# Gate and up projections as 2x2 block products with seven products each, in an eight-core layer kernel

## The chip, the cores and the metric

The program runs on all 8 cores of one Trainium2 chip. Each core works on its own batch entry of 2048 tokens and shares no data with the others. The metric is the device time in microseconds (us) of the slowest core. The engines of a core are TensorE (PE, matmuls; PEld is its weight load), VectorE (DVE), ScalarE (ACT), GpSimd (POOL) and SyncE (SP, which here only issues DMAs).

## The reference, cut to what matters

With D = 2048 and HID = 5632, for each batch entry x of 2048 tokens:

```
xn = layernorm(x)
s  = attn(xn)                      # K, V, Q projections, a sum over tokens, W_out projection
gate = silu(xn @ ((Wg - 128) * s_gate).T)      # 2048 -> 5632
up   =      xn @ ((Wu - 128) * s_up).T         # 2048 -> 5632
y    = (gate * up) @ ((Wd - 128) * s_down).T   # 5632 -> 2048
out  = x + s * silu(y)
```

Wg, Wu and Wd are int32 tensors with values from 0 to 255.

## The kernel before

All matmuls are bf16 products of a stationary block of 128 x 128 with a moving block of 128 x 512, summed in PSUM. There are eight PSUM banks of 512 float32 columns, `ps[0]` to `ps[7]`. Each engine runs its own list in the order written by hand (`prog_tensor`, `prog_vector`, `prog_scalar`, `prog_gpsimd`, `prog_sync`); the lists meet only at semaphores (`v_` counts on DVE, `a_` on ACT, `t_` on PE, `g_` on POOL, `d_` for DMAs).

The stages follow each other: K and V (L765, L775), Q with the token sum (L807, L789), W_out (L836, with transposes of xn in between at L819), gate and up (L854, L859), down (L870).

**W_out stage.** 64 tiles of 16 matmuls, four column chunks j of 16 token tiles. For each tile DVE copies the transposed xn from PSUM to `xnT` (L583), adds the bias to `xs` (L590) and adds the matmul result (L592, which counts `v_s`). `xs` goes to DRAM (`s_scr`), and its buffer of three is refilled by POOL (L431), rounded by ACT (L723) and transposed by PE.

**Gate and up.** For each of 44 row blocks m of 128 hidden units and each of four token columns n of 512 tokens, PE makes 16 gate matmuls and 16 up matmuls over `xnT`, which lies in SBUF with all 2048 tokens. ACT takes the silu of the gate bank (`sig`), and DVE multiplies up with it (L618). The results of the first 1024 tokens go to `hT` in SBUF, those of the last 1024 go through `hst` to DRAM (`h_scr`). The weights of block m+1 arrive by a DMA of POOL's queue, which turns int32 into bf16 (`load_wf`, L395 and L396). `sub_wf` (L572) takes 128 off them on DVE in two instructions, between two results of block m.

**Down.** 64 tiles t of 44 matmuls: two halves of 1024 tokens, in each four column chunks j, in each eight token tiles. The weights of a chunk are 4 DMAs (`load_wd`, L435) into one of two buffers, and DVE takes 128 off each quarter (`sub_wd`, L604). All eight chunks load their weights. Only two quarters of the first chunk are loaded before the stage begins. The second half's h comes from `h_scr` into the two buffers `hT` at t = 29 and t = 33, as soon as tiles 28 and 32 are done (L339), and is wanted at t = 32 and t = 36. Each tile ends in three DVE operations, one silu and a store (L634, L732, L637, L639, L342).

Of the kernel before, what the change touches and what calls it, by code (L numbers as in the profile page):

```python
# [6 lines left out]
F32 = mybir.dt.float32  # L7
BF16 = mybir.dt.bfloat16
# [16 lines left out]
SEG = 11  # L25

def build_program():
# [21 lines left out]
    h_scr = nc.dram_tensor("h_scr", [2, 128, NHT, 512], BF16, kind="Internal").ap()  # L50
# [54 lines left out]
    RD = Region(D0, LIMIT - D0)
# [23 lines left out]
    RC = Region(C0 + 4 * KB, 20 * KB)
    xs = [RC.al(f"xs{i}", [128, 512], F32) for i in range(3)]  # L130
    xnb = [RC.al(f"xnb{i}", [128, 512], BF16) for i in range(2)]
    x_y = [RC.al(f"x_y{i}", [128, 512], F32) for i in range(3)]
    boB = [RC.al(f"boB{i}", [128, 512], F32) for i in range(2)]
    RD = Region(D0, LIMIT - D0)
# [8 lines left out]
    RB = Region(B0, 88 * KB)
    hT = [RB.al(f"hT{i}", [128, NHT, 512], BF16) for i in range(2)]
    RD = Region(D0, LIMIT - D0)
    wd0 = RD.al("wdB0", [128, NHT, 512], BF16)
    RD = Region(F1_END, LIMIT - F1_END)
    fst = [RD.al(f"fst{i}", [128, 512], F32) for i in range(2)]
    RD = Region(D0 + 22 * KB, 10 * KB)
    sig = [RD.al(f"sig{i}", [128, 512], F32) for i in range(2)]  # L150
    hst = [RD.al(f"hst{i}", [128, 512], BF16) for i in range(3)]
    RA = Region(A0, 64 * KB)
    wd1 = RA.al("wdB1", [128, NHT, 512], BF16)
# [3 lines left out]
    wdB = [wd0, wd1]  # L157
# [23 lines left out]
    d_hs = [sem(f"d_hs{i}") for i in range(3)]  # L181
# [5 lines left out]
    d_hT = [sem("d_hT0"), sem("d_hT1")]  # L187
# [10 lines left out]
    v_wf, t_g, t_u, a_g, v_h = sem("v_wf"), sem("t_g"), sem("t_u"), sem("a_g"), sem("v_h")  # L198
# [10 lines left out]
    def prog_sync(e):  # L209
# [88 lines left out]
        for m in range(NHT):  # L298
            for n in (2, 3):
                c = m * 2 + n - 2  # L300
                e.wait_ge(v_h, m * 4 + n + 1)
                e.dma_start(h_scr[n - 2, :, m, :], hst[c % 3]).then_inc(d_hs[c % 3], 16)

        def load_sd(q):
            if q >= 2:
                e.wait_ge(v_fd, 8 * (q - 1))
            e.dma_start(sdB[q % 2], row(s_d[(q % 4) * 512:(q % 4 + 1) * 512])
                        .broadcast_to([128, 512])).then_inc(d_sd[q % 2], 16)

        def load_xs(t):  # L310
            hh, j, il = t // 32, (t // 8) % 4, t % 8
# [8 lines left out]
        e.wait_ge(t_u, 176)  # L320
        for i in range(3):
            e.wait_ge(d_ss[i], 16 * (22 if i == 0 else 21))
        load_sd(0)
        load_xs(0)
        load_xs(1)
        for i in range(3):
            e.wait_ge(d_hs[i], 16 * (30 if i == 0 else 29))
        for t in range(64):
            hh, j, il = t // 32, (t // 8) % 4, t % 8
# [5 lines left out]
            if t in (29, 33):  # L335
                g = (t - 29) // 4
                e.wait_ge(t_d, 28 + 4 * g)
                for s in range(4):
                    e.dma_start(hT[g][:, s * SEG:(s + 1) * SEG, :],  # L339
                                h_scr[g, :, s * SEG:(s + 1) * SEG, :]).then_inc(d_hT[g], 16)  # L340
            e.wait_ge(v_o, t + 1)
            e.dma_start(out[gi * 128:(gi + 1) * 128, j * 512:(j + 1) * 512],  # L342
                        s_f[t % 3]).then_inc(d_o[t % 3], 16)
        for i in range(3):
            e.wait_ge(d_o[i], 16 * (22 if i == 0 else 21))

    def prog_gpsimd(e):
# [64 lines left out]
        for m in range(3, NKT):  # L412
# [566 lines left out]
```

## Time and profile before

| what | value |
|---|---|
| median of 3 runs | 2915.52 us (2911.16 to 2916.01) |
| the profiled execution | 2927.41 us |
| its slowest core (core 3), first to last instruction | 2925.6 us |
| the other cores | 2885.8 to 2923.1 us |
| PE busy | 2786.9 us (95%) |
| DVE, ACT, POOL busy | 772.1, 416.3, 188.3 us |
| gate and up stage on core 3 | 1032.3 to 2247.9 us |
| down stage on core 3 | 2247.9 to 2925.6 us |
| mean granted TensorE clock of core 3 | 0.983 of full speed |

The profile is of one execution, on the slowest core. A matmul's duration there is from its issue to its last result, and matmuls overlap; the pace is read from the starts of two instructions with a known number of matmuls between them. A timeline row gives the start, the stretch that a run of like instructions takes, and in square brackets how long the engine had been idle and what ended the wait.

### The profile page before, as it was taken

The page shows a single profiled execution, that of the slowest core. Times are in us where ns is not written, and L with a number is a line of the kernel's source. Part 1 is how long each engine was busy: PE and PEld are TensorE (multiplying, and loading weights), DVE is VectorE, ACT ScalarE, POOL GpSimd, SP SyncE. Part 2 cuts the span into 40 slices and gives each one's busy share as a digit, 9 for nine tenths or more (in the row PEclk, how much of TensorE's full clock was granted, in tenths as well). Part 3 has the DMA queues.
Part 4 walks back from the last instruction along what each step waited for, and adds up shares of the span by engine and source line. Part 5 has one row for each costly group of instructions (what it writes and reads, how often), then busy time and mean ns, then how long its engine had stood idle before and what let it go on. Part 6 is the DMA issues. An engine that isn't in the chain of part 4 may idle for free.

```text
span 2925.6 us, 33956 instructions; the slowest of 8 cores (2885.8 to 2925.6 us)
## 1 busy us (share of the span) xinstructions
PE 2786.9 (95%) x13136; PEld 1268.2 (43%) x13136; DVE 772.1 (26%) x1319; ACT 416.3 (14%) x852; POOL 188.3 (6%) x261
## 2 busy tenths in 40 slices
PE   5999899989988999999999999999999899948999
PEld 2544344434443444444444444444444344423444
DVE  4833566001244411111111111111111322302222
ACT  3622232211111101011010110101100000000000
POOL 2410000000111100000000000000000000000000
PEclk9999999999999999999999999999999999979999
DMA  7842622555255421221222222222333777785661
GB/s 185 198 83 43 128 68 66 107 123 112 72 150 146 141 47 38 52 54 39 53 49 44 53 43 48 55 39 52 59 74 61 170 167 169 161 211 172 160 159 65
DMA packets 110800, 286.49 MB, mean 98 GB/s; under 512 B 14257, under 2 KB 37937, under 8 KB 102449
## 3 DMA queue, kind: packets, MB, share of 16 engines
q0 software_dynamic: 23184, 125.87, 25.2%
q1 hardware_dynamic: 87458, 158.46, 17.5%
q8 instruction: 106, 1.74, 0.2%
q14 instruction: 52, 0.43, 0.1%
HBM read 354.56 MB, written 55.58 MB: 140 GB/s over the span
## 4 chain that ended last, share of the span: by engine, by line
PE 80%; DMA 17%; SPq 1%; DVE 1%; issue 1%; POOL 0%; ACT 0%; DVEq 0%; ACTq 0%; POOLq 0%
PE ps L859 21%; PE ps L854 21%; DMA out<-s_f 10%; PE ps L870 9%; PE ps L836 7%; PE ps L775 7%; PE ps L765 7%; PE ps L807 6%; DMA p_t<-p_scr 2%; DMA s_scr<-xs 1%; DMA wvB<-wv 1%; DMA rop<-rope 1%; DMA wdB<-wd 1%; SPq L317 1%; DMA hT<-h_scr 1%; PE ps L789 1%
## 5 line engine op out<-in xcount | busy, mean ns | idle before, releaser
L870 PE MATMUL ps<-wdB,hT 128*128 128x512 bf16 x2816 | 616.0, 382 | 55.9 <-DMA hT<-h_scr 46.6
L854 PE MATMUL ps<-xnT,wgB 128*128 128x512 bf16 x2816 | 636.5, 379 | 0.0
L859 PE MATMUL ps<-xnT,wuB 128*128 128x512 bf16 x2816 | 636.5, 379 | 0.0
L870 PEld LDWEIGHTS ps<-wdB,hT 128*128 128x128 bf16 x2816 | 277.0, 98 | 394.7 <-issue 67.8
L854 PEld LDWEIGHTS ps<-xnT,wgB 128*128 128x128 bf16 x2816 | 275.6, 98 | 332.2
L859 PEld LDWEIGHTS ps<-xnT,wuB 128*128 128x128 bf16 x2816 | 275.5, 98 | 332.3
L729 ACT ACTIVATE sig<-ps,cst_sb 128x512 f32<-128x512 f32 x176 | 120.9, 687 | 1098.5 <-PE ps L854 1098.5
L765 PE MATMUL ps<-wkB,xn2T 128*128 128x512 bf16 x1024 | 237.9, 386 | 19.7 <-DVE kb L496 8.4
L775 PE MATMUL ps<-wvB,xn2T 128*128 128x512 bf16 x1024 | 235.3, 383 | 8.5 <-DMA wvB<-wv 8.5
L836 PE MATMUL ps<-woB,qT 128*128 128x512 bf16 x1024 | 237.5, 386 | 2.3 <-DVE woB L563 1.4
L807 PE MATMUL ps<-xn2T,wqB 128*128 128x512 bf16 x1024 | 222.9, 379 | 0.0
L618 DVE SCALAR_TENSOR_TENSOR hT<-ps,cst_sb,sig 128x512 bf16<-128x512 f32 x88 | 66.1, 751 | 535.5 <-PE ps L859 535.5
L618 DVE SCALAR_TENSOR_TENSOR hst<-ps,cst_sb,sig 128x512 bf16<-128x512 f32 x88 | 66.1, 751 | 493.3 <-PE ps L859 493.3
L765 PEld LDWEIGHTS ps<-wkB,xn2T 128*128 128x128 bf16 x1024 | 100.3, 99 | 142.9 <-issue 29.2
L775 PEld LDWEIGHTS ps<-wvB,xn2T 128*128 128x128 bf16 x1024 | 100.4, 98 | 132.5 <-issue 13.6
L807 PEld LDWEIGHTS ps<-xn2T,wqB 128*128 128x128 bf16 x1024 | 99.7, 98 | 123.0 <-issue 4.4
L836 PEld LDWEIGHTS ps<-woB,qT 128*128 128x128 bf16 x1024 | 99.1, 99 | 113.1 <-issue 10.7
L732 ACT ACTIVATE fst<-fst 128x512 f32<-128x512 f32 x64 | 40.3, 630 | 635.6 <-DVE fst L634 635.6
L634 DVE TENSOR_TENSOR fst<-ps,sdB 128x512 f32<-128x512 f32 x64 | 44.1, 690 | 281.8 <-PE ps L870 281.8
L395 POOL DMA_DIRECT2D wgB<-wg x44 | 23.3, 529 | 1123.6 <-PE ps L859 1123.4
L592 DVE TENSOR_TENSOR xs<-xs,ps 128x512 f32<-128x512 f32 x64 | 44.0, 687 | 123.9 <-PE ps L836 123.7
L500 DVE TENSOR_TENSOR vb<-ps,bkB 128x512 f32<-128x512 f32 x64 | 44.2, 691 | 122.7 <-PE ps L775 122.7
(70 smaller groups left out, 1089.8 us busy)
## 6 DMA issues: line engine op xcount, KB each, us to landing
wdB<-wd POOLq DMA_DIRECT2D x32, 1408.0 KB, 26.8
wgB<-wg POOLq DMA_DIRECT2D x44, 512.0 KB, 5.8
wuB<-wu POOLq DMA_DIRECT2D x44, 512.0 KB, 7.9
x_t<-x SPq DMA_DIRECT2D x16, 1024.0 KB, 8.6
x_y<-x SPq DMA_DIRECT2D x64, 256.0 KB, 3.3
s_scr<-xs SPq DMA_DIRECT2D x64, 256.0 KB, 2.1
s_f<-s_scr SPq DMA_DIRECT2D x64, 256.0 KB, 3.1
x_f<-x SPq DMA_DIRECT2D x64, 256.0 KB, 3.8
```

Source lines behind the costliest of these rows:

```text
L500: e.tensor_tensor(v_, ps[(2 * t + 1) % 4], bias[:, 1, :], ALU.add).then_inc(v_v, 1)
L592: e.tensor_tensor(xs[t % 3], xs[t % 3], ps[t % 4], ALU.add).then_inc(v_s, 1)
L618: e.scalar_tensor_tensor(dst, ps[(2 * g + 1) % 8], suP[:, m:m + 1], sig[g % 2], ALU.mult, ALU.mult).then_inc(v_h, 1)
L634: e.tensor_tensor(fst[t % 2], ps[t % 8], sdB[q % 2], ALU.mult).then_inc(v_fd, 1)
L729: e.activation(sig[g % 2], ps[(2 * g) % 8], AF.Silu, scale=sgP[:, m:m + 1]).then_inc(a_g, 1)
L765: ins = e.matmul(ps[(2 * t) % 4], xn2T[:, k, il * 128:(il + 1) * 128], wkB[slot][:, k, :], start=(k == 0), stop=(k == NKT - 1))
L775: ins = e.matmul(ps[(2 * t + 1) % 4], xn2T[:, k, il * 128:(il + 1) * 128], wvB[slot][:, k, :], start=(k == 0), stop=(k == NKT - 1))
L807: ins = e.matmul(ps[g % 3], wqB[m % 3][:, k, :], xn2T[:, k, n * 512:(n + 1) * 512], start=(k == 0), stop=(k == NKT - 1))
L836: ins = e.matmul(ps[t % 4], qT[:, k, il * 128:(il + 1) * 128], woB[j % 2][:, k, :], start=(k == 0), stop=(k == NKT - 1))
L854: ins = e.matmul(ps[(2 * g) % 8], wgB[m % 2][:, k, :], xnT[:, k, n * 512:(n + 1) * 512], start=(k == 0), stop=(k == NKT - 1))
L859: ins = e.matmul(ps[(2 * g + 1) % 8], wuB[m % 2][:, k, :], xnT[:, k, n * 512:(n + 1) * 512], start=(k == 0), stop=(k == NKT - 1))
L870: ins = e.matmul(ps[t % 8], hT[il // 4][:, k, (il % 4) * 128:(il % 4 + 1) * 128], wdB[q % 2][:, k, :], start=(k == 0), stop=(k == NHT - 1))
```

## The change

Each pair of gate block and up block is now the left matrix of a 2x2 block product. Its rows are gate and up, its columns are the lower and the upper eight of the 16 blocks of 128 input features. The right matrix is xn with the same two feature halves as rows and two token columns of 512 as columns. One such problem (m, p) covers row block m and the 1024 tokens of half p; there are 88. Strassen's scheme makes it out of seven products of 8 matmuls each, in the place of eight.

- PE: 88 x 7 x 8 = 4928 matmuls in the place of 5632. Product j of problem i writes bank (7i + j) mod 8.
- DVE: `weights(m)` takes 128 off both weight blocks, waits for that, and makes five bf16 sums or differences of 128 x 1024. `sums_b(p, ...)` makes five sums or differences of 128 x 4096 of xn for each half, once: those of half 0 in the last W_out chunk, those of half 1 at the start of gate and up. Per problem DVE makes five additions of 128 x 512 out of PSUM and two multiplications that give h.
- ACT: per problem two copies of a bank to SBUF and two silus. POOL: per problem three float32 additions or subtractions of 128 x 512.
- All h goes to DRAM, laid out by token tile, and comes back as eight buffers `hT[0]` to `hT[7]` of one token tile each. Four are loaded while the last two problems run, four after them, and each is loaded again for the second half right after its last use in the first.
- Three quarters of the first down weights are loaded during gate and up, the last one near its end. The second half takes the down chunks in the order 3, 2, 1, 0 and keeps the weights of 3 and 2, so six chunks are loaded and not eight.
- The last two row blocks are taken in the order (42,0), (43,0), (42,1), (43,1).
- The first gate and up weights are loaded at tile 2 of W_out and not during Q. The SBUF layout is new throughout.

```diff
-        for m in range(NHT):
             e.wait_ge(v_wf, m + 1)
-            for n in range(4):
-                ...
-                for k in range(NKT):
-                    ins = e.matmul(ps[(2 * g) % 8], wgB[m % 2][:, k, :], ...)
-                ins.then_inc(t_g, 1)
-                for k in range(NKT):
-                    ins = e.matmul(ps[(2 * g + 1) % 8], wuB[m % 2][:, k, :], ...)
-                ins.then_inc(t_u, 1)
+        def product(i, j, a, b):
+            for k in range(8):
+                ins = e.matmul(bank(i, j), a[:, k, :], b[:, k, :], start=(k == 0), stop=(k == 7))
+            ins.then_inc(t_m, 1)
+        for i, (m, p) in enumerate(PROBLEMS):
+            ...
+            e.wait_ge(v_wf, m + 1)
+            if i == 0:
+                e.wait_ge(v_xt, 64)
+                e.wait_ge(v_s, 64)
+            if i >= 2:
+                e.wait_ge(v_c22, i - 1)
+            ...
+            product(i, 0, u_hi, b_21m11)
+            if i >= 1:
+                e.wait_ge(a_m4, i)
+            product(i, 1, ws[:, 1], b_22)
+            ...   # products 2 to 6 likewise, each behind the release of its bank by problem i-1
+            product(i, 6, ws[:, 3], b_11p12)
```

```diff
-        def sub_wf(m):
+        def weights(m):
             e.wait_ge(d_wf[m % 2], 32 * (m // 2 + 1))
-            for buf in (wgB[m % 2], wuB[m % 2]):
+            g, u, ws = wgB[m % 2], wuB[m % 2], wsB[m % 2]
+            for buf in (g, u):
                 flat = buf.rearrange("p k c -> p (k c)")
                 ins = e.tensor_scalar(flat, flat, -128.0, None, ALU.add)
+            own(ins)
+            for w, (x0, x1, op) in enumerate(((u[:, 0:8], u[:, 8:16], ALU.add),
+                                              (g[:, 0:8], g[:, 8:16], ALU.add),
+                                              (g[:, 0:8], u[:, 8:16], ALU.add),
+                                              (u[:, 0:8], g[:, 0:8], ALU.subtract),
+                                              (g[:, 8:16], u[:, 8:16], ALU.subtract))):
+                ins = e.tensor_tensor(ws[:, w], x0, x1, op)
             ins.then_inc(v_wf, 1)
```

DVE's list for one problem (`own` waits for the instruction it is given):

```diff
+        for i, (m, p) in enumerate(PROBLEMS):
+            e.wait_ge(a_m4, i + 1)
+            e.wait_ge(t_m, 7 * i + 3)
+            ...
+            e.tensor_tensor(c21, m4s, bank(i, 2), ALU.add).then_inc(v_c21, 1)
+            e.wait_ge(a_m5, i + 1)
+            e.wait_ge(t_m, 7 * i + 4)
+            e.tensor_tensor(c12, m5s, bank(i, 3), ALU.add).then_inc(v_c12, 1)
+            if i == 0:
+                for which in range(2, 5):
+                    sums_b(1, which)
+            e.wait_ge(g_m45, i + 1)
+            ...
+            e.wait_ge(t_m, 7 * i + 5)
+            e.tensor_tensor(m145, m45, bank(i, 4), ALU.add).then_inc(v_m145, 1)
+            if p == 1 and m < NHT - 2:
+                weights(m + 1)
+            if (m, p) == (NHT - 2, 0):
+                weights(NHT - 1)
+            e.wait_ge(v_m145, i + 1)
+            e.wait_ge(t_m, 7 * i + 6)
+            e.tensor_tensor(c11, m145, bank(i, 5), ALU.add).then_inc(v_c11, 1)
+            e.wait_ge(t_m, 7 * i + 7)
+            e.wait_ge(v_c11, i + 1)
+            e.tensor_tensor(m145, m145, bank(i, 6), ALU.add).then_inc(v_c22, 1)
+            for half in range(2):
+                ...
+                e.scalar_tensor_tensor(hst[c % 4], (c21, c22)[half], suP[:, m:m + 1], (c11, sig2)[half],
                                        ALU.mult, ALU.mult).then_inc(v_h, 1)
```

POOL and SP:

```diff
+        for i, (m, p) in enumerate(PROBLEMS):
+            if i >= 2 and PROBLEMS[i - 1][1] == 1 and PROBLEMS[i - 1][0] + 2 < NHT:
+                load_wf(PROBLEMS[i - 1][0] + 2)
+            if i in (70, 72, 74):
+                load_wd(0, i // 2 - 34)
+            if i == NPR - 2:
                 load_wd(0, 0)
+            ...
+            e.tensor_tensor(m45, m4s, m5s, ALU.subtract).then_inc(g_m45, 1)
+            ...
+            e.tensor_tensor(c22, c12, c21, ALU.subtract).then_inc(g_dif, 1)
+            ...
+            e.tensor_tensor(c22, c22, m145, ALU.add).then_inc(g_c22, 1)
...
+                e.dma_start(h_scr[4 * n:4 * n + 4, :, m, :].rearrange("t p c -> p t c"),
+                            hst[c % 4].rearrange("p (t c) -> p t c", t=4)).then_inc(d_hs[c % 4], 16)
+            if i == NPR - 3:
+                for b in range(4):
+                    e.wait_ge(d_hs[b], 16 * (NPR - 2) // 2)
+                for il in range(4):
+                    load_hT(il, 0)
...
-            if t in (29, 33):
-                g = (t - 29) // 4
-                e.wait_ge(t_d, 28 + 4 * g)
-                ...
+            if 24 <= t < 32:
+                e.wait_ge(t_d, t + 1)
+                load_hT(il, 1)
```

Down on PE:

```diff
         for t in range(64):
+            if t == 0:
+                e.wait_ge(v_c22, NPR - 1)
+            ...
+            if q in (0, 4):
+                e.wait_ge(d_hT[il], 16 * (1 + q // 4))
+            if t == 0:
+                down(0, (1, 2, 3))
+            elif t == 1:
+                down(1, (1, 2, 3))
+                down(0, (0,))
+                down(1, (0,))
```

## Rows read from the trace of the kernel before

**Rows 1.** The page: busy time of each engine.

```profile
PE 2786.9 (95%) x13136; PEld 1268.2 (43%) x13136; DVE 772.1 (26%) x1319; ACT 416.3 (14%) x852; POOL 188.3 (6%) x261
```

**Rows 2.** Timeline (start us, us) of gate and up; the last row begins down.

```profile
1032.29 3.62 PE L854 MATMUL ps<-xnT,wgB 128*128 128x512 bf16 x16
...
1139.35 3.62 PE L859 MATMUL ps<-xnT,wuB 128*128 128x512 bf16 x16
...
1142.80 3.62 PE L854 MATMUL ps<-xnT,wgB 128*128 128x512 bf16 x16
1143.21 0.75 DVE L618 SCALAR_TENSOR_TENSOR hst<-ps,cst_sb,sig 128x512 bf16<-128x512 f32 x1 [6.16 <-PE ps L859]
...
1157.62 0.68 DVE L572 TENSOR_SCALAR wgB<-wgB 128x2048 bf16<-128x2048 bf16 x1
1158.22 0.69 DVE L572 TENSOR_SCALAR wuB<-wuB 128x2048 bf16<-128x2048 bf16 x1
...
2247.86 19.16 PE L870 MATMUL ps<-wdB,hT 128*128 128x512 bf16 x88
```

**Rows 3.** Windows: busy us of PE, PEld, DVE, ACT, POOL; granted clock, DMA share, GB/s.

```profile
1400.00:1600.00 200.00, 200.00 (x929) 90.66 (x927) 30.46 (x44) 19.92 (x29) 7.38 (x14) 1.00 0.24 47
```

**Rows 4.** Groups of instructions on DVE, POOL and ACT: durations of the nearest forms.

```profile
L583 DVE COPY xnT<-ps 128x512 bf16<-128x512 bf16 x64 | 26.8, 418 | 76.7 <-PE ps L819 76.7
L590 DVE TENSOR_TENSOR xs<-xs,boB 128x512 f32<-128x512 f32 x64 | 44.4, 694 | 0.0
L517 DVE TENSOR_TENSOR rd<-crs 128x256 f32<-128x256 f32 x32 | 13.6, 425 | 5.5 <-DVE crs L513 5.5
L376 POOL TENSOR_TENSOR pst<-kb,vb 128x512 bf16<-128x512 f32 x16 | 20.4, 1275 | 26.9 <-DVE vb L500 26.6
L729 ACT ACTIVATE sig<-ps,cst_sb 128x512 f32<-128x512 f32 x176 | 120.9, 687 | 1098.5 <-PE ps L854 1098.5
```

**Rows 5.** Timeline of the down stage: DVE frees PE, and PE's four waits.

```profile
2267.02 1.63 DVE L604 TENSOR_SCALAR wdB<-wdB 128x5632 bf16<-128x5632 bf16 x1 [18.00 <-DMA wdB<-wd]
...
2268.79 2.53 PE L870 MATMUL ps<-wdB,hT 128*128 128x512 bf16 x11 [1.77 <-DVE wdB L604]
2278.87 285.50 PE L870 MATMUL ps<-wdB,hT 128*128 128x512 bf16 x1309 [7.54 <-DVE wdB L604]
2601.91 39.88 PE L870 MATMUL ps<-wdB,hT 128*128 128x512 bf16 x176 [37.54 <-DMA hT<-h_scr]
2650.82 268.94 PE L870 MATMUL ps<-wdB,hT 128*128 128x512 bf16 x1232 [9.02 <-DMA hT<-h_scr]
```

**Rows 6.** Timeline of PE alone, where it comes back from an idle stretch.

```profile
314.75 5.47 PE L765 MATMUL ps<-wkB,xn2T 128*128 128x512 bf16 x16 [6.34 <-DVE kb L496]
...
325.75 3.61 PE L765 MATMUL ps<-wkB,xn2T 128*128 128x512 bf16 x16 [2.08 <-DVE kb L496]
...
828.00 0.58 PE L819 MATMUL ps<-idtb,xnb 128*128 128x128 bf16 x4 [3.03 <-ACT xnb L723]
828.38 6.38 PE L836 MATMUL ps<-woB,qT 128*128 128x512 bf16 x16
...
900.68 0.38 PE L819 MATMUL ps<-idtb,xnb 128*128 128x128 bf16 x4 [3.03 <-ACT xnb L723]
900.91 3.61 PE L836 MATMUL ps<-woB,qT 128*128 128x512 bf16 x16
```

**Rows 7.** Timeline of W_out: DVE's addition in one tile.

```profile
1006.83 0.69 DVE L592 TENSOR_TENSOR xs<-xs,ps 128x512 f32<-128x512 f32 x1 [2.06 <-PE ps L836]
```

**Rows 8.** DMA issues: KB each, median us to landing.

```profile
wuB<-wu POOLq DMA_DIRECT2D x44, 512.0 KB, 7.9
h_scr<-hst SPq DMA_DIRECT2D x88, 128.0 KB, 2.5
hT<-h_scr SPq DMA_DIRECT2D x8, 1408.0 KB, 16.1
wdB<-wd POOLq DMA_DIRECT2D x32, 1408.0 KB, 26.8
```

More of the change, by code:

```diff
@@ L25 @@
 SEG = 11
+J_OF = (0, 1, 2, 3, 3, 2, 1, 0)
+LOAD_OF = (0, 1, 2, 3, 3, 2, 4, 5)
+SLOT_OF = (0, 1, 0, 1, 1, 0)
+PROBLEMS = tuple((m, p) for m in range(NHT - 2) for p in range(2)) + tuple(
+    (m, p) for p in range(2) for m in (NHT - 2, NHT - 1))
+NPR = len(PROBLEMS)
+WD0_SEGS = (1, 2, 3, 0)
 def build_program():
@@ L130, in build_program @@
[L130 to L134, printed above, removed]
+    RA = at(0, 12)
+    wqB = [RA.al(f"wqB{i}", [128, NKT, 128], BF16) for i in range(3)]
+    RA = at(12, 10)
+    p_t = [RA.al(f"p_t{i}", [128, PCOL], BF16) for i in range(2)]
+    RA = at(12, 10)
+    a_row = RA.al("a_row", [1, D], F32)
@@ L143, in build_program @@
[L143 to L153, printed above, removed]
+        wsB.append(RD.al(f"wsB{i}", [128, 5, 8, 128], BF16))
@@ new lines, in build_program @@
+    RD = at(188, 16)
+    m4s = RD.al("m4s", [128, 512], F32)
+    m5s = RD.al("m5s", [128, 512], F32)
+    m45 = RD.al("m45", [128, 512], F32)
+    c21 = RD.al("c21", [128, 512], F32)
+    c12 = RD.al("c12", [128, 512], F32)
+    m145 = RD.al("m145", [128, 512], F32)
+    c22 = RD.al("c22", [128, 512], F32)
+    c11 = RD.al("c11", [128, 512], F32)
+    RD = at(89, 6)
+    hst = [RD.al(f"hst{i}", [128, 512], BF16) for i in range(4)]
+    sig2 = RD.al("sig2", [128, 512], F32)
+    RA = at(0, 44)
@@ L154, in build_program @@
+    hT = [RA.al(f"hT{i}", [128, NHT, 128], BF16) for i in range(4)]
+    wd0 = at(45, 44).al("wdB0", [128, NHT, 512], BF16)
+    RA = at(89, 44)
+    hT += [RA.al(f"hT{i}", [128, NHT, 128], BF16) for i in range(4, 8)]
+    wd1 = at(133, 44).al("wdB1", [128, NHT, 512], BF16)
+    wdB = [wd0, wd1]
+    RA = at(177, 28.5)
+    fst = [RA.al(f"fst{i}", [128, 512], F32) for i in range(2)]
     sdB = [RA.al(f"sdB{i}", [128, 512], F32) for i in range(2)]
@@ L180, in build_program @@
     d_wf = [sem("d_wf0"), sem("d_wf1")]
-    d_hs = [sem(f"d_hs{i}") for i in range(3)]
+    d_hs = [sem(f"d_hs{i}") for i in range(4)]
     d_wd = [[sem(f"d_wd{i}_{s}") for s in range(4)] for i in range(2)]
@@ L186, in build_program @@
     d_o = [sem(f"d_o{i}") for i in range(3)]
-    d_hT = [sem("d_hT0"), sem("d_hT1")]
+    d_hT = [sem(f"d_hT{i}") for i in range(8)]
     v_eps, v_bn, v_mv = sem("v_eps"), sem("v_bn"), sem("v_mv")
@@ L625, in prog_vector, with sub_wd @@
-        sub_wd(0, 2)
-        sub_wd(0, 3)
+                if j == 3 and 8 <= il < 13:
+                    sums_b(0, il - 8)
+                if t == 61:
+                    weights(0)
+        def sub_wd(n, s):
+            slot = SLOT_OF[n]
+            e.wait_ge(d_wd[slot][s], 16 * (1, 1, 2, 2, 3, 3)[n])
+            flat = wdB[slot][:, s * SEG:(s + 1) * SEG, :].rearrange("p k c -> p (k c)")
+            e.tensor_scalar(flat, flat, -128.0, None, ALU.add).then_inc(v_wd, 1)
+        sums_b(1, 0)
@@ L872, in down @@
-            if segs[-1] == 3:
+                    ins = e.matmul(ps[t % 8], hT[il][:, k, :], wdB[SLOT_OF[n]][:, k, :],
+                                   start=(k == order[0] * SEG), stop=(k == order[3] * SEG + SEG - 1))
+            if segs[-1] == order[3]:
                 ins.then_inc(t_d, 1)
         for t in range(64):
-            if t < 8:
-                if t < 4:
-                    e.wait_ge(v_h, 173 + t // 2)
-                    down(t, (0, 1))
-                    if t == 3:
-                        for u in range(4):
-                            down(u, (2, 3))
-                else:
-                    e.wait_ge(v_h, 173 + t // 2)
-                    down(t, (0, 1, 2, 3))
-            else:
-                if t in (32, 36):
-                    e.wait_ge(d_hT[(t - 32) // 4], 64)
+            q, il = t // 8, t % 8
```

272 lines of the change are left out of this document (157 added, 115 removed).

## The prediction

> **What bounds the kernel now.** I read the page first: PE is busy 95% of the span, no other engine above 26% [rows 1]. The timeline of gate and up gives PE's pace: 16 matmuls start 3.45 us before the next 16, 215.8 ns each [rows 2]. The window within that stage has PE busy for all of its 200 us, at a granted clock of 1.00 [rows 3]. The stage from 1032.29 to 2247.86 is 1215.6 us [rows 2], and 5632 x 0.2158 = 1215.4. So PE sets this stage alone, and every matmul removed is worth 215.8 ns, if the others still keep ahead of it. DVE waits long there (6.16 us before a result) [rows 2].
>
> The down stage's 2816 matmuls are 607.7 us at that pace. The timeline of PE in it shows four waits [rows 5]: 1.77 and 7.54 us for the first chunk's weights, 37.54 and 9.02 us for the second half's h. Behind three of them PE is also slow: 1309 matmuls in 285.5 us and not 282.6, 176 in 39.9 and not 38.1, 1232 in 268.9 and not 266.0, together 7.5 us.
>
> **Matmuls.** 704 fewer: 704 x 0.2158 = -151.9 us. A product of 8 takes P = 1.726 us, a problem 7P = 12.08 us.
>
> **Is another engine late inside a problem?** DVE starts 0.41 us after PE has moved on [rows 2]. Without `weights`, a problem costs DVE five additions at 0.69 and two multiplications at 0.75, 5.0 us; ACT four at about 0.69, 2.8 us; POOL three at 1.28, 3.8 us [rows 2, 4]. All are below 12.08. Eight banks and seven products mean that the bank of product j is wanted again eight products later, 7P after its end, and the longest release is a copy or an addition. `m45` on POOL is ready at about 2P + 0.41 + 0.69 + 1.4 = 6.0 us and wanted at 5P = 8.6. The last chain (m145, c22 on POOL, the second h) ends about 3.4 us into the next problem, whose first DVE operation is wanted at 3P = 5.2. These cost nothing; were that cover gone, each microsecond would be paid 88 times.
>
> **`weights` is not covered.** It stands behind m145 of the odd problem and PE waits for it before the very next problem. From that problem's start: product 4 is done at 5P = 8.63; DVE begins m145 at 9.04. Two DVE instructions with no wait between them start one 0.60 us after the other though each takes 0.68 [rows 2], so 0.08 less than its duration. The weights begin at 9.65. Two subtractions are 0.60 + 0.68, the wait for the second about 0.17, to 11.10. Then five bf16 additions of 128 x 1024. No row shows one. Float32 additions of 256 and 512 columns take 425 and 694 ns [rows 4]: one column in 1.05 ns and 156 ns besides. One column a cycle gives 1.23 us for 1024, two a cycle 0.69. The bf16 copy of 512 columns takes 418 ns and so moves two [rows 4]; I take two: 4 x 0.61 + 0.69 = 3.13, to 14.23. PE starts 0.14 us behind DVE's end [rows 5], at 14.37, against 12.08: **2.29 us of stall for 43 of the 44 blocks, +98.5 us**. With one column a cycle it would be 2.67 more each. The nearest row of the same operation (float32, 694 ns) speaks for one, the nearest row of the same type (the copy) for two.
>
> The Trainium skill (VectorE: DVE Perf Modes, The perf-mode tier table) has `tensor_tensor` on bf16 in SBUF at twice its float32 rate: the sum below by it, 115 us more by the operation's own row. No run here has shown it yet.
>
> **Start of the stage.** DVE idles 2.06 us per W_out tile [rows 7]. Five `sums_b` of 4096 columns cost 4096/2 columns, 2.3 us, plus 0.17: 0.4 too much per tile, 2.0 us in all. `weights(0)` (4.6 us) after tile 61 leaves the last addition about 2.5 us late. PE now waits for this last addition (0.27 + 0.69 + 0.14 = 1.1 us). Together +3.6 us. The five sums of half 1 (12 us) delay problem 0's results, but the last sum is made some 17 us after W_out's end and wanted at 19: nothing. At one column a cycle these would cost some 20 us.
>
> **The late block.** `weights(43)` stands in problem 84, where POOL issues its load. POOL gets there 2.8 us in, the second DMA is issued 0.8 later and lands after 7.9 [rows 8], at 11.5 against 9.65: +1.8 us. All other weight loads have a whole problem more.
>
> **h through DRAM.** 176 stores in the place of 88, each of 512 pieces of 256 bytes and not 128 of 1024. A store takes 2.5 us now [rows 8]; by pieces it would be 10. Four buffers give two problems, 24 us, and DMA is busy 24% in this stage [rows 3]. Nothing, with cover down to a store of 24 us; behind that DVE would wait with the second h and PE one product later. SP's queue holds only these stores.
>
> **Into down.** Call the last product's end E. h of half 0 is complete at about E - 18, and four loads of 1.44 MB in one go took 16.1 us (median of the landings) [rows 8]: they are there at E - 2. Three quarters of the weights have been there for long; the fourth is wanted after 66 matmuls, at E + 14, and DVE is through by E + 5. PE has four tiles of 9.5 us, to E + 38. `hT[4]` to `hT[7]` are issued at about E + 6, in competition with four weight DMAs (26.8 us [rows 8]); wanted at E + 38, 47, 57 and 66, second weights at E + 76. No stall; if the two add up one behind the other, some 45 us, still none. So 9.3 us of waits go.
>
> **Second half.** Each `hT` is loaded eight tiles (76 us) before its use and no weight load is due from tile 24 to tile 40. The 46.6 us go, and with them the slow stretches: in all 46.6 + 9.3 + 7.5 = -63.4 us.
>
> **The sum**, against the profiled execution: 2927.4 - 151.9 + 98.5 + 3.6 + 1.8 - 63.4 = 2816.0 us. The median of the runs is 11.9 us lower. If that is a shorter wait for h, the wait is gone anyway and 2816 stands; if it is anything else, 2804. I take **2812 us**, 3.5% below 2915.5.
>
> **The rivals.**
> - *The clock falls at every stall* [rows 6]: up to 80 us more, 2892; at a third of them 2840. For it: 10 of 16 at 3.03 us, and the stall comes 43 times. Against it: none after 2.08. The Trainium skill (TensorE: Matmul & The Clock Gate, A second HAM failure mode) tells of a kernel whose short idle times between groups of matmuls made the clock swing; the rows at 3.03 agree, that at 2.08 does not. Chance 0.15.
> - *The bf16 additions run one column a cycle* (slower). Place: `weights`, stall 4.96 us. 43 x 2.67 = 115, start of the stage 20: 2947, above the time before. At 4.96 us the clock would fall as after 6.34, another 80: 3027. It decides from 103/43 = 2.4 us more per block than I have, 4.7 us in all. For it: the float32 additions. Against it: the copy at 418 ns. Chance 0.12.
> - *Down is not freed*: loads of h and weights hold each other up as at tile 32, where PE waited 37.54 us [rows 5]; 15 to 60 us more, 2827 to 2872. Chance 0.08.
> - *The stall is hidden, or half of it*: DVE is early or the additions faster. 2714 to 2763. Chance 0.04.
> - *POOL is in the way of `weights`*: its subtraction c12 - c21 ends at about 9.4 us, 0.2 before `weights` begins [rows 2, 4]. If it is later and the two engines hold each other up, each block loses up to 1.28 us: 55 us, 2867. Chance 0.04. The Trainium skill (SBUF — State Buffer, Who interferes with whom) has such instructions block each other entirely; no row here shows it.
>
> **How the numbers follow.** My forecast has 0.57, with a range of its own of 2795 to 2835 (0.4 us either way on each stall is 17 us; 2804 from the median). The range for 8 in 10 takes in the clock case and most of the down case: 2785 to 2900. A change of under 0.2% can't be told from none here. Slower: the additions' case, 0.12. Same: 0.02, from several of the dearer cases together. Faster: the rest, 0.86.
>
> **What the changed profile would show.** Gate and up from start to end about 1168 us; PE waiting on DVE's `weights` 42 to 43 times for 2.1 us each; the new additions at 0.69 us; the granted clock 1.00 in that stage; no wait for `hT` over 1 us; 16 matmuls never slower than 3.6 us but at the start. Wrong if these additions take 1.2 us, if matmuls of 427 ns pace stand behind each stall, or if PE waits at products 1 to 6.

## The result and the profile after

The changed kernel takes 2875.8 and 2877.3 us; the kernel before takes 2911.2 to 2916.0. The ratio is 0.987 (0.9853 to 0.9887), so the change makes the kernel 1.3% faster where 3.5% was forecast. The profiled execution took 2875.79 us, its slowest core 2874.2 us. Some executions are slower by some per cent, with one die or both at a lower granted clock; only undisturbed executions and cores are compared here.

The stages of that core against those of the core shown before:

| stage | before | after | difference | forecast |
|---|---|---|---|---|
| up to the start of gate and up | 1032.3 | 1036.4 | +4.1 | +3.6 |
| gate and up | 1215.6 | 1204.7 | -10.9 | -51.6 |
| down | 677.7 | 633.1 | -44.6 | -63.4 |
| span | 2925.6 | 2874.2 | -51.4 | -111.4 |

The page of after: PE's busy line, the costliest wait, and two DMA rows (KB each, median us to landing).

```profile
PE 2668.0 (93%) x12184; PEld 1205.9 (42%) x12432; DVE 1255.4 (44%) x1981; ACT 527.3 (18%) x1028; POOL 540.0 (19%) x517
...
L956 PE MATMUL ps<-xnT,wuB 128*128 128x512 bf16 x691 | 198.6, 436 | 96.8 <-DVE wsB L645 91.1
...
wuB<-wu POOLq DMA_DIRECT2D x44, 512.0 KB, 8.8
h_scr<-hst SPq DMA_DIRECT2D x176, 128.0 KB, 7.2
```

Against [rows 1], DVE has gone from 772 to 1255 us of work and POOL from 188 to 540. PE's wait for the sums that `weights` makes has 91.1 us.

PE alone in the timeline of after, core 0 (it answers to [rows 2, 5]):

```profile
1036.42 3.43 PE L956 MATMUL ps<-xnT,wuB 128*128 128x512 bf16 x8 [4.77 <-DVE xs L665]
1039.69 3.62 PE L956 MATMUL ps<-xnT,wsB 128*128 128x512 bf16 x16
...
1067.19 3.15 PE L956 MATMUL ps<-xnT,wuB 128*128 128x512 bf16 x7 [4.89 <-DVE wsB L645]
...
1503.86 1.89 PE L956 MATMUL ps<-xnT,wuB 128*128 128x512 bf16 x8 [2.00 <-DVE wsB L645]
1505.58 3.62 PE L956 MATMUL ps<-xnT,wsB 128*128 128x512 bf16 x16
...
1530.19 2.71 PE L956 MATMUL ps<-xnT,wuB 128*128 128x512 bf16 x8 [2.00 <-DVE wsB L645]
1532.70 4.52 PE L956 MATMUL ps<-xnT,wsB 128*128 128x512 bf16 x15
...
2241.14 38.15 PE L1003 MATMUL ps<-wdB,hT 128*128 128x512 bf16 x172
2285.11 11.50 PE L1003 MATMUL ps<-wdB,hT 128*128 128x512 bf16 x43 [5.82 <-DMA hT<-h_scr]
2306.15 562.02 PE L1003 MATMUL ps<-wdB,hT 128*128 128x512 bf16 x2544 [9.54 <-DMA hT<-h_scr]
```

The stall is shown as 2.00 us both at 1503.86 and at 1530.19 (it costs 2.17, since the last matmul's end is shown 0.17 after its issue slot), but what follows differs. After the first, eight matmuls take 1.72 us to the next row. After the second they take 2.51. PE's weight loads show the pace there:

```profile
1531.42 0.15 PEld L956 LDWEIGHTS ps<-xnT,wuB 128*128 128x128 bf16 x1 [0.27 <-issue]
...
1531.85 0.15 PEld L956 LDWEIGHTS ps<-xnT,wuB 128*128 128x128 bf16 x1 [0.28 <-issue]
```

They are 0.43 us apart, which is 1.2 GHz, the lower of the two levels of the granted clock, against 0.216 at 2.4 GHz. So a block takes either 26.34 us from stall to stall or 28.02. On core 0, 23 of the 41 ordinary blocks have the 1.68 us more; over all cores it stands behind 187 of some 333 stalls (56%). On core 0 it also stands behind PE's wait at the start of the stage, the stall of the first block and that of the late block: 26 times 1.68 us is 43.7 us. The windows give the granted clock, 1.00 in [rows 3] (busy us of PE, PEld, DVE, ACT, POOL; clock, DMA share, GB/s):

```profile
1400.00:1600.00 200.00, 184.84 (x809) 81.92 (x825) 108.54 (x153) 38.37 (x58) 65.84 (x59) 0.97 0.33 62
...
2241.00:2254.00 13.00, 12.89 (x60) 5.87 (x61) 3.64 (x4) 0.19 (x1) 1.64 (x1) 1.00 0.87 302
2254.00:2306.00 52.00, 36.63 (x159) 15.95 (x159) 4.66 (x7) 1.89 (x3) 2.16 (x4) 0.87 0.97 208
```

The last two lie at the start of down, where the DMA engines are busy 87% and 97% of the time. The timeline of SP, POOL and DVE there:

```profile
2231.58 2.33 SPq L330 DMA_DIRECT2D hT<-h_scr  x4
...
2242.91 6.62 SPq L336 DMA_DIRECT2D h_scr<-hst  x2
...
2254.54 0.57 POOL L471 DMA_DIRECT2D wdB<-wd  x1 [10.59 <-DMA h_scr<-hst]
...
2255.41 0.43 SPq L330 DMA_DIRECT2D hT<-h_scr  x1
...
2257.84 2.11 SPq L330 DMA_DIRECT2D hT<-h_scr  x3
...
2272.22 0.69 DVE L738 TENSOR_TENSOR s_f<-s_f,x_f 128x512 f32<-128x512 f32 x1 [9.88 <-DMA x_f<-x]
```

E, the end of the last product, is 2241.14. The first four loads of h are issued at E - 9.6 and not E - 18. The last two stores stand behind them: they land 10.7 and 5.6 us after issue, the last at about E + 13. Only then do four weight DMAs and `hT[4]` to `hT[7]` start, all together. `hT[4]` lands 30 us after its issue and `hT[5]` 48, against 16.1 in [rows 8]; PE waits 5.82 and 9.54 us for them, and then nothing more to the end.

### The profile page after: what moved, and what is told of

Read it like the earlier page. It is cut to its first block, busy times and chain, and to the rows that moved or that the text cites. A ratio compares the mean times of both kernels' runs of the same rounds, so it can differ in the third digit from the quotient of the medians.

```text
span 2874.2 us, 36357 instructions; the slowest of 8 cores (2854.3 to 2874.2 us)
## 1 busy us (share of the span) xinstructions
PE 2668.0 (93%) x12184; PEld 1205.9 (42%) x12432; DVE 1255.4 (44%) x1981; ACT 527.3 (18%) x1028; POOL 540.0 (19%) x517
## 3 DMA queue, kind: packets, MB, share of 16 engines
q1 hardware_dynamic: 168866, 181.53, 21.4%
## 4 chain that ended last, share of the span: by engine, by line
PE 81%; DVE 7%; DMA 7%; issue 3%; SPq 0%; POOL 0%; ACT 0%; DVEq 0%; ACTq 0%; POOLq 0%
PE ps L956 33%; PE ps L1003 19%; PE ps L919 7%; PE ps L887 7%; PE ps L877 7%; PE ps L948 6%; DVE wsB L645 4%; DMA hT<-h_scr 2%; DMA wvB<-wv 1%; DMA s_scr<-xs 1%; DVE wgB L638 1%; DMA rop<-rope 1%; DVE wuB L638 1%; DMA p_t<-p_scr 1%; PE ps L901 1%
## 5 line engine op out<-in xcount | busy, mean ns | idle before, releaser
L1003 PE MATMUL ps<-wdB,hT 128*128 128x512 bf16 x2759 | 608.7, 380 | 18.4 <-DMA hT<-h_scr 15.4
L956 PE MATMUL ps<-sumB,wsB 128*128 128x512 bf16 x2071 | 467.6, 379 | 2.2
L956 PE MATMUL ps<-xnT,wsB 128*128 128x512 bf16 x1379 | 326.6, 388 | 1.7 <-issue 0.2
L956 PEld LDWEIGHTS ps<-sumB,wsB 128*128 128x128 bf16 x2112 | 206.7, 98 | 249.1
L956 PE MATMUL ps<-xnT,wuB 128*128 128x512 bf16 x691 | 198.6, 436 | 96.8 <-DVE wsB L645 91.1
L956 PEld LDWEIGHTS ps<-xnT,wsB 128*128 128x128 bf16 x1408 | 142.4, 101 | 181.5 <-issue 27.4
L498 POOL TENSOR_TENSOR c<-c,m 128x512 f32<-128x512 f32 x88 | 128.3, 1458 | 446.5 <-DVE m L711 446.5
L956 PE MATMUL ps<-xnT,wgB 128*128 128x512 bf16 x689 | 164.9, 379 | 0.8
L956 PEld LDWEIGHTS ps<-xnT,wuB 128*128 128x128 bf16 x704 | 71.9, 106 | 206.0 <-issue 146.7
L495 POOL TENSOR_TENSOR c<-c,c 128x512 f32<-128x512 f32 x88 | 113.9, 1294 | 195.1 <-DVE c L693 195.1
L690 DVE TENSOR_TENSOR c<-m4s,ps 128x512 f32<-128x512 f32 x88 | 60.5, 687 | 198.2 <-PE ps L956 198.2
```

Source lines behind the costliest of these rows:

```text
L495: e.tensor_tensor(c22, c12, c21, ALU.subtract).then_inc(g_dif, 1)
L498: e.tensor_tensor(c22, c22, m145, ALU.add).then_inc(g_c22, 1)
L690: e.tensor_tensor(c21, m4s, bank(i, 2), ALU.add).then_inc(v_c21, 1)
L956: ins = e.matmul(bank(i, j), a[:, k, :], b[:, k, :], start=(k == 0), stop=(k == 7))
L1003: ins = e.matmul(ps[t % 8], hT[il][:, k, :], wdB[SLOT_OF[n]][:, k, :], start=(k == order[0] * SEG), stop=(k == order[3] * SEG + SEG - 1))
```

## The experiments on the clock

**spread.** The parts of `weights(m+1)` go between DVE's results, for row blocks 2 to 42: part 0 is the two subtractions and the first two sums, parts 1 to 3 are one sum each.

```diff
+            early = p == 1 and 1 <= m < NHT - 2
+            if early:
+                weights(m + 1, 0)
             e.wait_ge(a_m4, i + 1)
...
             e.tensor_tensor(c21, m4s, bank(i, 2), ALU.add).then_inc(v_c21, 1)
+            if early:
+                weights(m + 1, 1)
...
             e.tensor_tensor(c12, m5s, bank(i, 3), ALU.add).then_inc(v_c12, 1)
+            if early:
+                weights(m + 1, 2)
...
             e.tensor_tensor(m145, m45, bank(i, 4), ALU.add).then_inc(v_m145, 1)
-            if p == 1 and m < NHT - 2:
+            if early:
+                weights(m + 1, 3)
+            elif p == 1 and m < NHT - 2:
                 weights(m + 1)
```

> The changed kernel with the seven instructions of weights(m+1) no longer in one piece behind m145 of the odd problem, but the two subtractions and two additions ahead of c21 and one addition each behind c21, c12 and m145 of the same problem (blocks 2 to 42; the first and the last block as before). Theory A (the stretches at 1.2 GHz are caused by the 2.17 us stalls): 41 stalls of 2.17 us go, 89 us, and with them some 24 slow stretches of 1.7 us, 40 us; about 2747 us, granted clock 1.00 in gate and up. Rival B (the clock falls because of the schedule of seven short products or the load on the chip, not of the stall): only the 89 us go, 2787 us, with the slow stretches still there. Rival C (DVE has no room before c21 and the delay comes back at a later product): above 2800 us, with waits of PE on c21 or c12.

Measured: 2749.9 to 2751.0 us, ratio to before 0.9386 (0.9302 to 0.947). PE on core 4:

```profile
1516.60 1.89 PE L969 MATMUL ps<-xnT,wuB 128*128 128x512 bf16 x8
...
1523.51 5.34 PE L969 MATMUL ps<-sumB,wsB 128*128 128x512 bf16 x24
1528.69 1.89 PE L969 MATMUL ps<-xnT,wuB 128*128 128x512 bf16 x8
```

Problems follow each other in 12.09 us (1516.60 to 1528.69), which is 56 x 0.2158, with no stall and no stretch at the lower level; the window from 1400 to 1600 has a granted clock of 1.00. The kernel is 126 us faster than after, and all of it lies in this stage: it takes 1076.7 to 1079.4 us on the eight cores, for 1202.0 to 1206.0 in after. The stalls taken away (41 of 2.17 us) are 89 us of it. The other 37 us are the lower clock behind them. So the clock's price comes with the stalls, and both go together.

**bstall_b.** The kernel before, with `sub_wf` behind the last result of the block and not behind its second, so that PE stalls though no product is Strassen's.

```diff
-                if n == 1 and m + 1 < NHT:
+                if n == 3 and m + 1 < NHT:
                     sub_wf(m + 1)
```

> The kernel before, with its subtraction of 128 from the weights of block m+1 moved behind the last result of block m, so that PE waits once per block: 0.41 + 0.67 + 1.29 + 0.14 = 2.5 us, shown as 2.3 us idle, 43 times, 108 us. Theory A (an idle stretch of this length once per some 27 us is enough for the clock to fall in a good part of the cases, whatever the matmuls belong to): slow stretches of about 1.7 us behind half of the stalls or more, 42 us or more; about 3065 us. Rival B (the clock loss belongs to the products of the changed kernel): 3022 us, granted clock 1.00 in gate and up.

Measured: 3052.95 us (one run). Two stalls on core 5:

```profile
1525.62 3.61 PE L854 MATMUL ps<-xnT,wgB 128*128 128x512 bf16 x16 [2.46 <-DVE wuB L572]
...
1555.87 5.29 PE L854 MATMUL ps<-xnT,wgB 128*128 128x512 bf16 x16 [2.46 <-DVE wuB L572]
```

The second is followed by 1.68 us of loss, as in after, but this happens behind only some 99 of 334 stalls (30%) though each is longer; half or more had been expected. The loss doesn't need the seven products, and the length alone doesn't decide it.

**dose28 and dose16.** The stall made longer and shorter. dose28 makes the fifth sum twice, one behind the other; dose16 takes 128 off the gate block ahead of c21.

```diff
                 ins = e.tensor_tensor(ws[:, w], x0, x1, op)
+            own(ins)
+            ins = e.tensor_tensor(ws[:, w], x0, x1, op)
             ins.then_inc(v_wf, 1)
```

```diff
+            if early:
+                subs(m + 1, (wgB,))
             e.wait_ge(a_m4, i + 1)
```

> The changed kernel with the last sum of weights made twice, with a wait between: the stall is 2.17 + 0.77 = 2.94 us, shown as 2.8 idle, 42 times, +32 us. Theory A (the longer the idle stretch, the more of the stalls are followed by a slow stretch): over 80% of the stalls and not 56%, 2876 + 32 + 17 or more = 2925 us. Rival B (what counts is when the stall comes, not its length in this range): a share of 30 to 60% as at 2.17 and 2.63 us, 2890 to 2910 us.

> The changed kernel with the subtraction for the gate weights moved ahead of c21 of the odd problem, so that the stall is 2.17 - 0.60 = 1.57 us, shown as 1.4 idle. Slow stretches followed 56% of the stalls of 2.17 us, 30% of those of 2.63 us (in the kernel before) and 14% of those of 2.94 us, so length alone does not set the share. Theory A (what counts is when the stalls come, but one of 1.57 us is too short at any time): share below 5%, 2876 - 41 x 0.6 - 40 = 2811 us, granted clock 1.00 in gate and up. Rival B (timing alone counts also here): a share of 10% or more, 2818 us or more.

Measured: dose28 2880.4 us and dose16 2822.1 us (one run each). Core 5 of dose28, then core 5 of dose16:

```profile
1288.54 3.20 PE L958 MATMUL ps<-xnT,wuB 128*128 128x512 bf16 x8 [2.80 <-DVE wsB L647]
...
1507.00 3.19 PE L958 MATMUL ps<-xnT,wuB 128*128 128x512 bf16 x8 [2.80 <-DVE wsB L647]
...
1535.44 1.89 PE L958 MATMUL ps<-xnT,wuB 128*128 128x512 bf16 x8 [2.80 <-DVE wsB L647]
...
1725.36 3.24 PE L958 MATMUL ps<-xnT,wuB 128*128 128x512 bf16 x8 [2.80 <-DVE wsB L647]
```

```profile
1514.59 1.89 PE L965 MATMUL ps<-xnT,wuB 128*128 128x512 bf16 x8 [1.40 <-DVE wsB L649]
...
1540.33 1.89 PE L965 MATMUL ps<-xnT,wuB 128*128 128x512 bf16 x8 [1.40 <-DVE wsB L649]
```

| stall as shown | kernel | stalls with the lower clock behind them |
|---|---|---|
| 1.40 us | dose16 | 0 of about 320 |
| 2.00 us | after | 187 of 333 |
| 2.46 us | bstall_b | 99 of 334 |
| 2.8 us | dose28 | 45 of 330 |

The stall of 1.40 us costs only itself. Of the three longer ones the share falls as the stall grows, so a stall of 2.80 us in dose28 costs the kernel hardly more than one of 2.00 in after: 34 us more of stalls and some 30 less of lost clock. It is not that longer stalls are safe: in after the first block's stall, shown as 4.9 us, has the lower clock behind it on all eight cores.

Which stalls are hit is not a matter of chance either. The three rows of dose28 that take 3.2 us are the only ones from 1288 to 1726, and each is eight stalls behind the one before; on the other cores too it is mostly one in eight. In bstall_b it is every third or fourth, in after nearly every second, seldom with two in a row that are spared. So within one kernel the loss comes back in a regular rhythm of the stalls. The four kernels differ in how the stalls lie in time as well as in their length (a block takes 30.2 us in bstall_b, 26.3 in after, 27.1 in dose28), and no run changes one without the other. What sets the rhythm stays open. Neither expectation held for dose28: a longer stall doesn't lose more at each, and 14% is below the 30 to 60% of the rival.

## The experiments on the down stage

**brev.** The kernel before, with only the order of the down chunks of the change: six weight loads and not eight, h still loaded at t = 29 and 33.

```diff
+J_OF = (0, 1, 2, 3, 3, 2, 1, 0)
+LOAD_OF = (0, 1, 2, 3, 3, 2, 4, 5)
+SLOT_OF = (0, 1, 0, 1, 1, 0)
...
-        for q in range(1, 8):
+        for q in range(1, 6):
             if q >= 2:
-                e.wait_ge(t_d, 8 * (q - 1))
+                e.wait_ge(t_d, (8, 16, 40, 48)[q - 2])
```

> The kernel before with one part of the change alone: the second half takes the down chunks in the order 3, 2, 1, 0 and keeps the weights of 3 and 2, so that six chunks are loaded; h of the second half is still loaded at tiles 28 and 32 into the two big buffers. Theory A (the 46.6 us of waits for h came from sharing the DMA engines with the weights of chunk 4): four loads land within 14 us, wanted 28 us later, no wait; 2915 - 46.6 - 4.7 = 2864 us. Rival B (they came from loading h only four tiles ahead): waits of more than 10 us stay.

Measured: 2873.2 and 2876.0 us, ratio 0.9861 (0.9834 to 0.9888). Core 4:

```profile
2266.55 3.97 PE L876 MATMUL ps<-wdB,hT 128*128 128x512 bf16 x11 [3.96 <-DVE wdB L608]
2275.57 24.65 PE L876 MATMUL ps<-wdB,hT 128*128 128x512 bf16 x104 [5.04 <-DVE wdB L608]
```

These 9.0 us for the first weights are left; PE doesn't wait for h at all, so the 37.54 and 9.02 of [rows 5] are gone. The order of the chunks alone is worth as much as the whole change (0.9861 against 0.987). The seven products, with their stalls, the clock behind them and the waits for h at the start of down, add nothing to it that can be measured.

**hfirst.** In after, the second chunk's weights wait until `hT[7]`, the last one, is there.

```diff
         for n in range(1, 6):
+            if n == 1:
+                e.wait_ge(d_hT[7], 16)
```

> The changed kernel, with POOL waiting for hT[7] to be there before it issues the loads of the second down weights. Theory A (h of tiles 4 to 7 is late, 5.8 and 9.5 us, because its loads share the DMA engines with the four weight loads): the 15.4 us of waits and 3.8 us of slow matmuls behind them go, about 2857 us; the loads of h land within 16 us of issue. Rival B (the loads are late because the last stores of h take 9 us each and are issued late): the waits stay above 5 us, no gain over 8 us. Rival C (the weights are then late themselves): a wait of PE on wdB at tile 8, time as it was.

Measured: 2899.1 to 2904.1 us, ratio 0.993 (0.9879 to 0.998): by the times some 25 us slower than after, though the intervals of the two ratios just meet. Core 4:

```profile
2341.08 3.92 PE L1005 MATMUL ps<-wdB,hT 128*128 128x512 bf16 x11 [18.15 <-DVE wdB L682]
2362.44 4.85 PE L1005 MATMUL ps<-wdB,hT 128*128 128x512 bf16 x11 [17.45 <-DVE wdB L682]
```

The waits for h are gone: `hT` lands 10.5 to 21.4 us after its issue. In their place PE waits 35.9 us at tile 8 for DVE's subtractions on the second weights.

**both.** spread and hfirst together.

> Both edits above at once. They act in different stages and should add: 2747 - 19 = 2728 us if both of my theories hold, 2768 us if the slow stretches stay, 2747 us if only h first is of no use.

Measured: 2773.5 to 2774.5 us, ratio 0.9467 (0.9306 to 0.9629): 24 us behind spread, clear of the scatter of the runs, as hfirst is 25 behind after. PE waits 37.5 us for `wdB`. The two effects add.

**early and best.** `hT[4]` to `hT[6]` are placed over buffers free at E and issued there, ahead of the last stores; the second weights wait for `hT[6]` and not for the stores. best has spread's sums too, and `weights(0)` in six pieces from tile 49.

```diff
         for i, (m, p) in enumerate(PROBLEMS):
+            if i == NPR - 1:
+                e.wait_ge(t_m, 7 * NPR)
+                for il in range(4, 7):
+                    load_hT(il, 0)
```

> The changed kernel with three edits at the start of down: hT[7] and not hT[4] lies over the buffers of the last stores; the loads of hT[4] to hT[6] are issued as soon as the last product is done, ahead of the last stores; the second down weights are issued when hT[6] is there, with no wait for the stores. Theory A (the DMA engines are the limit between the last product E and tile 8, and the changed kernel leaves them idle for 13 us while it waits for stores that take 9 us): h lands at about E + 12, the weights from then to E + 40, both waits of PE go; 2876 - 15.4 - 3.8 = about 2857 us. Rival B (the load of weights is late again, as with the kernel that only held the weights back): a wait of PE on wdB at tile 8, 2870 us or more.

> The kernel with the sums of weights spread over the odd problem, with the three edits at the start of down, and with weights(0) made in six pieces behind tiles 49 to 54 of W_out instead of in one piece behind tile 61. If the parts add: 2750 - 19 - 5 (the last addition of W_out is not late any more, and the slow matmuls behind that wait go) = 2726 us. If down is not freed, 2745 us.

Measured: early 2901.2 to 2905.1 us, 0.995 (0.9925 to 0.9975); best 2768.7 to 2776.0, 0.9507 (0.9483 to 0.9532). Again 34 us of waits for `wdB`, and 7.4 and 4.3 for the last `hT`. DVE on core 4 of best shows why. Its list holds each subtraction (L685) behind a token tile's last additions, and these wait for loads of 256 KB:

```profile
2160.78 0.69 DVE L750 TENSOR_TENSOR s_f<-s_f,fst 128x512 f32<-128x512 f32 x1 [9.00 <-DMA s_f<-s_scr]
2170.38 0.69 DVE L752 TENSOR_TENSOR s_f<-s_f,x_f 128x512 f32<-128x512 f32 x1 [8.90 <-DMA x_f<-x]
...
2214.09 0.69 DVE L750 TENSOR_TENSOR s_f<-s_f,fst 128x512 f32<-128x512 f32 x1 [14.16 <-DMA s_f<-s_scr]
...
2224.28 1.62 DVE L685 TENSOR_SCALAR wdB<-wdB 128x5632 bf16<-128x5632 bf16 x1
```

The weights themselves had landed some 28 us after their issue at 2136 to 2138, so by 2166. The small loads of `s_f` and `x_f` behind them took up to 44 us (3.2 and 3.9 in the median of the whole run), and DVE came to the third subtraction only at 2224.28.

**hfirst_sub.** hfirst, with the four subtractions of the second weights ahead of all tile results.

```diff
         sub_wd(0, 0)
+        for s in range(4):
+            sub_wd(1, s)
...
-            if 3 <= il < 7 and q in (0, 1, 2):
+            if 3 <= il < 7 and q in (1, 2):
```

> The kernel that issues the second down weights only when hT[7] is there, with one edit more: DVE takes 128 off the four quarters of these weights before it begins with the results of the tiles, and not behind tiles 3 to 6. In the kernel without it PE waited 35.9 us in three waits for these subtractions. Theory A (the weights themselves had landed 27 us after their issue; DVE came late to them since its tile results, which stand in front in its list, waited for the small loads of s and x that were queued behind the weight DMAs): those waits fall from 35.9 to below 5 us, 2900 - 35 - 4 = about 2862 us. Rival B (the weights landed late, the DMA engines are the limit): the waits stay at 20 us or more, 2890 us or more.

Measured: 2911.5 us (one run). No wait at tile 8 any more, but 38.5 us for `wdB` at tile 16:

```profile
2362.91 40.73 PE L1007 MATMUL ps<-wdB,hT 128*128 128x512 bf16 x173 [4.11 <-DVE fst L737]
...
2435.52 4.66 PE L1007 MATMUL ps<-wdB,hT 128*128 128x512 bf16 x11 [21.92 <-DVE wdB L682]
```

DVE had waited 27.00 us for a load of `s_f` that SP issued only at 2337.76 and that landed at 2356: SP issues it behind a store of `out`, which landed 14.7 us after its issue at 2322.91, right behind the next four weight DMAs of 2321. PE's 4.11 us at tile 12 are this lateness too: DVE frees its PSUM bank late. The stall has moved by one chunk.

**early3 and best3.** early and best with those subtractions first, the second weights issued at E, and the small loads issued before the wait for the stores; `hT[7]` goes last.

```diff
         load_sd(0)
         load_xs(0)
-        load_hT(4, 0)
         load_xs(1)
+        for b in range(4):
+            e.wait_ge(d_hs[b], 16 * NPR // 2)
+        load_hT(7, 0)
```

> The changed kernel with the loads of hT[4] to hT[6] and of the second down weights both issued as soon as the last product is done (none waits for the stores of h), hT[7] over the buffers of the stores and loaded last, and the subtractions of the second weights ahead of the tile results on DVE. Theory A: all of it lands by about E + 50, no wait of PE over 1 us in down; 2876 - 19 = 2857 us. Rival B (h lands late again in competition with the weights, as in the changed kernel): waits for hT of 5 us or more, 2865 to 2880 us.

> The same edits at the start of down, with the sums of weights spread over the odd problem and weights(0) spread over tiles 49 to 54 of W_out. If the parts add: 2750 - 19 - 5 = 2726 us. If h is late in competition with the weights: 2735 to 2745 us.

Measured: early3 2880.7 to 2884.3 us, 0.9864 (0.9842 to 0.9886); best3 2752.0 to 2761.3, 0.9441 (0.9409 to 0.9472). best3, core 2:

```profile
2166.94 88.00 PE L1018 MATMUL ps<-wdB,hT 128*128 128x512 bf16 x399 [2.88 <-DMA hT<-h_scr]
...
2278.43 1.86 PE L1018 MATMUL ps<-wdB,hT 128*128 128x512 bf16 x4 [17.22 <-DVE wdB L684]
```

2.9 us for h, and 29.4 for `wdB`, again at tile 16. None of the four arrangements beats that of after, which loads h and weights at once and pays 15.4 us; early3 and best3 come level with it by the ratio (0.9864 to 0.987, 0.9441 to 0.9386, the intervals overlap) and are no faster by the time. The fastest kernel measured is spread, with 2750 us against 2915.

## Why the prediction was wrong

- **Matmuls** and **their pace: right.** 4928 x 0.2158 = 1063.5 us is in the stage's 1204.7.
- **`weights` is not covered: right.** 2.00 us of idle time in the view and 2.17 of stall, forecast 2.1 and 2.29. The bf16 additions take 682 to 692 ns (forecast 0.69), so the rival with one column a cycle is out. With the first block (5.06 us, as the sums of half 1 had made DVE late, which was charged at nothing) and the late block (3.5, forecast 4.1) the stalls are 97.6 us, forecast 100.3. That the two lie so close is in part luck: the 41 ordinary stalls were 0.12 us shorter each (-4.9 us), the first one 2.8 us longer. The 1168 us given for the stage among the signs is a slip, its own terms make 1164.
- **Another engine late inside a problem: right.** PE waits for none at products 1 to 6.
- **The clock behind such a stall, "so I charge nothing": wrong, and this is the largest miss.** 1204.7 - 1063.5 - 97.6 = 43.6 us, the 26 stretches of 1.68. The one row at 2.08 us of idle time [rows 6] was taken as the answer for 43 stalls, though at 3.03 the trace had both outcomes. Six of 16 without a loss at 3.03 should have told that one such row settles nothing. The rival "the clock falls at every stall" named the mechanism and, at a third of its price, 2840; the loss came to 44 of its 80 us. spread, with the stalls gone, dose16, with shorter ones, and bstall_b, with stalls and no Strassen product, show it. The Trainium skill (TensorE: Matmul & The Clock Gate, A second HAM failure mode) tells of a kernel in which short idle times between groups of matmuls let the clock fall and rise again, and throughput is lost between the bursts although the median matmul shows the full rate. The rows at 1503.86 and 1530.19 agree: of two like stalls, the second has matmuls at 1.2 GHz behind it.
- **Start of the stage: right** (+4.1 for +3.6).
- **Into down, "No stall": wrong, by 18.8 us of the stage** (15.4 of waits, 3.4 of slow matmuls behind them: 44 in 11.50 us and 2596 in 562.02). The step placed the first h loads at E - 18 and the next at E + 6. Both came later, at E - 9.6 and about E + 14: stores of h stood behind a 1.44 MB weight load and then behind the h loads. The h loads then shared the DMA engines with the weights, so that `hT[4]` was there at E + 44, wanted at E + 38. The rival "down is not freed" has this, at the low end of its 15 to 60. By brev, which has other loads at this place, 9.0 us of waits stay too.
- **Second half: right.** The 46.6 us are gone, and brev shows that the order of the chunks does it, with h still loaded late. In the prediction this gain came from loading `hT` early; the absent weight load was only half of the reason given, and it is enough.

The sum for the span: forecast 2814.2 us, measured 2874.2; +43.6 clock, -2.7 stalls, +0.5 start, +18.8 down is +60.2 of the +60.0.

## What to carry to other kernels

Before crediting the removed matmuls, find the work that the saving adds to another engine's list and ask where PE waits for it: 152 us of matmuls removed gave 11 here, and moving the seven instructions of `weights` between others gave 126 more. A short stall that comes once per block should be priced with the lower clock behind it at some share of the blocks (here 14 to 56% for stalls shown as 2.0 to 2.8 us, none at 1.4), above all where the trace has both outcomes for like stalls. Where freeing one load moves the stall to the next, look at the small loads behind the large ones and at the in-order list that waits for them.

## What was not expected of the hardware

**A store of h is not dearer in pieces of 256 bytes.** Two pairs of stores in after, the first issued at 1507.0 right behind the weight loads, the second at 1517.7 with none under way:

```profile
L336 SPq DMA_DIRECT2D h_scr<-hst x2: 359/359/359, 1507.0 to 1507.7; - x2
...
DMA to landing us min/median/max: 8.0/8.2/8.3
...
L336 SPq DMA_DIRECT2D h_scr<-hst x2: 360/360/360, 1517.7 to 1519.8; - x2
...
DMA to landing us min/median/max: 1.9/2.0/2.0
```

Alone, 512 pieces of 256 bytes land in 2.0 us, no later than 128 of 1024 before (median 2.5). Behind the weight loads they take 8. The median of 7.2 on the page lies between two kinds; in spread, where the first store of a pair is issued ahead of the weight loads, it is 2.0.

**DVE and POOL hold each other up.** The timeline of after:

```profile
1061.32 1.27 POOL L495 TENSOR_TENSOR c<-c,c 128x512 f32<-128x512 f32 x1 [1.95 <-DVE c L693]
...
1061.63 1.50 DVE L638 TENSOR_SCALAR wgB<-wgB 128x2048 bf16<-128x2048 bf16 x1
...
1505.14 1.27 POOL L498 TENSOR_TENSOR c<-c,m 128x512 f32<-128x512 f32 x1 [6.18 <-DVE m L711]
1505.19 1.76 DVE L721 SCALAR_TENSOR_TENSOR hst<-c,cst_sb,c 128x512 bf16<-128x512 f32 x1 [0.19 <-ACT c L841]
```

A multiplication that took 0.75 us in the kernel before takes 1.76 when it starts 0.05 behind POOL's addition, a subtraction of 0.69 takes 1.50. Both end 0.54 us after POOL, as if they had begun shortly before its end. All 88 of the first multiplication average 1235 ns, those of the second 756. POOL's additions of L498, beside the first, average 1458 ns and not 1275. It is off PE's path but in the first block. The Trainium skill (SBUF — State Buffer, Who interferes with whom) has an instruction of DVE with two SBUF inputs, or in a two-port mode, contend with one of GpSimd that reads SBUF, and the one that comes second fully blocked for the whole of the other. These rows agree within some 0.2 us.
